# Attention plus expert FFN: unweighed downs with tokens on partitions, three unsplit first pairs, and reordered residues and loads

### Which function is being tuned?

```python
xn = layernorm(x)                                    # x: 4 x 512 x 128
# attention over channels, one head, on a second layernorm of xn
h = layernorm(xn) * norm_w + norm_b
q, k, v = split(h @ qkv_w.T + qkv_b)
w = softmax(einsum('ncq,nck->nqk', q, k * scale), axis=2)
s = einsum('nqk,nck->ncq', w, v) @ proj_w.T + proj_b + xn
# 16 experts of width 352, the best 8 of each token count
logits = xn @ router_w.T
dense_w = zeros(T, 16); dense_w[top8] = softmax(top8 logits)
hid = silu(einsum('th,efh->etf', xn, gate_w)) * einsum('th,efh->etf', xn, up_w)
out = einsum('te,eth->th', dense_w, einsum('etf,ehf->eth', hid, down_w))
x = x + s * silu(out)
```

### Which lines change?

For the 16 own pairs the down product uses the hidden rows as stationary side (128 tokens of them at a time) and the down weights as moving side, so the tokens come out on the partitions, unweighed, in one of two PSUM banks. VectorE multiplies them with the token's routing weight, a scalar for each partition, and adds them to `acc` in SBUF. At pair 18 a matmul with the identity turns `acc` into the PSUM halves to which the cross pairs' downs are added; the last four of these run half by half. GpSimd weighs only the cross pairs, so the routing patterns shrink from 20 to 4. Pairs 0 to 2 are multiplied whole in float32, without split. The residues are on GpSimd but for those of pairs 3, 19, 20 and 21. The router is one float32 product. The attention's inputs load after more of the weights, and its steps stand two pairs later. The rings of `up` banks shrink from 4 to 3.

```diff
-GATE_RING, UP_RING, S_RING = 2, 4, 5
+GATE_RING, UP_RING, DOWN_RING, S_RING = 2, 3, 2, 5
 W_RING = 10
 H_RING = 10
 AHEAD = 3
-LAG = 4
-POOL_LO = (1, 2, 5, 8, 11, 14, 17, 20)
-LONE_LOADS = 8
-WARM_UP, WARM_MID, WARM_END = 36, 3, 8
-
-BIAS, GRAM, KEYS, SCORES, MIX, FOLD, Z_T, OUT = 2, 5, 6, 7, 11, 12, 14, 16
+WHOLE = 3
+OWN_LAG, CROSS_LAG = 2, 4
+DVE_LO = (3, 19, 20, 21)
+WARM_UP, WARM_MID, WARM_END = 36, 3, 4
+
+OTHER, BIAS, DENSE_T, Z, GRAM, KEYS, SCORES, MIX, FOLD, Z_T, OUT = 3, 4, 5, 6, 7, 8, 9, 13, 14, 16, 18
 
...
+
+    def downs_after(n):
+        own = [n - OWN_LAG] if 0 <= n - OWN_LAG < E else []
+        return own + ([n - CROSS_LAG] if n - CROSS_LAG >= E else [])
+
+    LATE = range(PAIRS - CROSS_LAG, PAIRS)
...
         up_ps = [psum[:, GATE_RING + r, :] for r in range(UP_RING)]
-        ffn_ps, misc = psum[:, 6, 0:T], psum[:, 7, :]
-        bias_ps = psum[:, 6, :]
+        down_ps = [psum[:, GATE_RING + UP_RING + r, 0:T] for r in range(DOWN_RING)]
+        ffn_ps = [slot[:, 0:P] for slot in down_ps]
+        misc = psum[:, 7, :]
         x_ps = [up_ps[UP_RING - 1 - j][:, 0:P] for j in range(CH)]
 
         stage = sb("stage", [P, PAIRS, 3, 2, P])
@@ -67,7 +72,8 @@
...
 
-            def load_downs(i):
-                a, b = i * LONE_LOADS // 2, (i + 1) * LONE_LOADS // 2
-                sp.dma_start(stage[:, a:b, 2, :, :].rearrange("p c b m -> p c (b m)"), w_all[:, a:b, 4 * P:6 * P]
-                             ).then_inc(s_wdown[i], 16)
-
             sp.dma_start(x_sb[:, 0, :], x[:, 0, :]).then_inc(s_xown[0], 16)
             sp.dma_start(cut(stage, 0, (0, 1)), w_all[:, 0, 0:2 * P]).then_inc(s_wfirst[0], 16)
             sp.dma_start(cut(stage, 0, (1, 2)), w_all[:, 0, 2 * P:4 * P]).then_inc(s_wfirst[1], 16)
-            load_gate_up(1)
-            load_gate_up(2)
+            for c in range(1, WHOLE + 1):
+                load_gate_up(c)
+            sp.dma_start(stage[:, 0:WHOLE + 1, 2, :, :].rearrange("p c b m -> p c (b m)"),
+                         w_all[:, 0:WHOLE + 1, 4 * P:6 * P]).then_inc(s_wdown, 16)
+            load_pair(4)
             sp.dma_start(x_sb[:, CH:LT, :], x[:, CH:LT, :]).then_inc(s_xother, 16)
-            load_gate_up(3)
+            load_pair(5)
             sp.dma_start(col_sb[:, :], columns).then_inc(s_cols, 16)
             sp.dma_start(bqk_bc[:, :], bias_row.broadcast_to([P, 2 * D])).then_inc(s_bqk, 16)
-            load_gate_up(4)
-            load_downs(0)
-            for c in range(5, LONE_LOADS):
-                load_gate_up(c)
-            load_downs(1)
-            for c in range(LONE_LOADS, PAIRS):
+            for c in range(6, PAIRS):
                 load_pair(c)
             sp.dma_start(xT_sb[:, :], xT).then_inc(s_xT, 16)
             for k in range(2):
@@ -222,40 +230,75 @@
                 nc.tensor.matmul(dst, hi, pair[:, 1, :], start=False, stop=False)
...
+            def whole(dst, n, k):
+                for b in range(2):
+                    last = nc.tensor.matmul(dst[:, b * T:(b + 1) * T], stage[:, n, k, b, :], xnT[:, :], start=True,
+                                            stop=True)
+                return last
+
+            def split(dst, n, k):
+                w = n % W_RING
+                for b in range(2):
+                    last = product(dst[:, b * T:(b + 1) * T], w_hi[:, w, k, b, :], w_lo[:, w, k, b, :], x2)
+                return last
+
             def gate(n):
...
+                dst = gate_ps[n % GATE_RING]
+                if n < WHOLE:
+                    pe.wait_ge(s_wload[n] if n else s_wfirst[0], 16)
+                    whole(dst, n, 0).then_inc(s_gate, 1)
+                else:
+                    if n == WHOLE:
+                        pe.wait_ge(s_xlo, 1)
+                    wait_lo(pe, n, 1)
+                    split(dst, n, 0).then_inc(s_gate, 1)
 
...
-                wait_lo(pe, n)
...
+                if n < WHOLE:
+                    if n == 0:
+                        pe.wait_ge(s_wfirst[1], 16)
+                    whole(dst, n, 1).then_inc(s_up, 1)
+                else:
+                    wait_lo(pe, n)
+                    split(dst, n, 1).then_inc(s_up, 1)
+
+
+            def down_own(m):
+                pe.wait_ge(s_hid, m + 1)
+                if m == 0:
+                    pe.wait_ge(s_wdown, 16)
+                if m >= DOWN_RING:
+                    pe.wait_ge(s_acc, CH * (m - DOWN_RING + 1))
+                for j in range(CH):
+                    for b in range(2):
+                        last = nc.tensor.matmul(down_ps[m % DOWN_RING][:, j * P:(j + 1) * P],
+                                                h[:, m % H_RING, b * T + j * P:b * T + (j + 1) * P],
+                                                stage[:, m, 2, b, :], start=(b == 0), stop=(b == 1))
+                last.then_inc(s_down, 1)
+
+
+            def turn_acc():
+                pe.wait_ge(s_acc, CH * E)
+                for k in range(CH):
+                    nc.tensor.matmul(ffn_ps[k], acc[:, k, :], ident[:, :], start=True, stop=False)
+
+
+            def down_cross(m, k, stop=False):
+                pe.wait_ge(s_weigh, weighed(m, k))
                 for b in range(2):
-                    last = product(up_ps[n % UP_RING][:, b * T:(b + 1) * T], w_hi[:, w, 1, b, :], w_lo[:, w, 1, b, :],
-                                   x2)
-                last.then_inc(s_up, 1)
-
-            def down(m):
-                pe.wait_ge(s_weigh, m + 1)
-                if m < LONE_LOADS:
-                    pe.wait_ge(s_wdown[2 * m // LONE_LOADS], 16)
-                if m == 0:
-                    pe.wait_ge(s_biasc, 2)
-                for b in range(2):
-                    last = nc.tensor.matmul(ffn_ps, stage[:, m, 2, b, :], h[:, m % H_RING, b * T:(b + 1) * T],
-                                            start=(m == 0 and b == 0), stop=(m == PAIRS - 1 and b == 1))
-                last.then_inc(s_down, 1)
+                    last = nc.tensor.matmul(ffn_ps[k], stage[:, m, 2, b, :],
+                                            h[:, m % H_RING, b * T + k * P:b * T + (k + 1) * P],
+                                            start=False, stop=(stop and b == 1))
+                return last
 
             def keep_busy(k):
                 for _ in range(k):
-                    nc.tensor.matmul(bias_ps[:, 0:P], warm[:, :], warm[:, :], start=True, stop=True)
+                    nc.tensor.matmul(down_ps[1][:, 0:P], warm[:, :], warm[:, :], start=True, stop=True)
...
 
             def router():
-                pe.wait_ge(s_xlo, CH)
-                pe.wait_ge(s_rt, 2)
-                for j in range(CH):
-                    c = slice(j * P, (j + 1) * P)
-                    last = product(misc[:, j * E:(j + 1) * E], x2[:, 0, c], x2[:, 1, c], rt2)
+                pe.wait_ge(s_rtc, 16)
+                for j in range(CH):
+                    pe.wait_ge(s_xnT[j], 1)
+                    last = nc.tensor.matmul(misc[:, j * E:(j + 1) * E], xnT[:, half(j)], rt_raw[:, :], start=True,
+                                            stop=True)
                 last.then_inc(s_logit, 1)
 
...
+                pe.wait_ge(s_biasc, 2)
+                pe.wait_ge(s_wide, CH)
                 for j in range(CH):
                     last = nc.tensor.transpose(misc[:, j * P:(j + 1) * P],
...
             keep_busy(WARM_END)
             router()
-            for n in range(PAIRS + LAG):
-                if n < PAIRS:
-                    gate(n)
-                    up(n)
-                if n >= LAG:
-                    down(n - LAG)
-                if n == 1:
+            for n in range(PAIRS):
+                gate(n)
+                up(n)
+                for m in downs_after(n):
+                    if m < E:
+                        down_own(m)
+                    else:
+                        for k in range(CH):
+                            down_cross(m, k)
+                if n == DENSE_T:
                     dense_transpose()
+                if n == E + OWN_LAG:
+                    turn_acc()
                 if n == BIAS:
                     bias_products()
                 if n == GRAM:
@@ -354,18 +404,18 @@
                     transpose_z()
                 if n == OUT:
                     att_out()
+            for k in range(CH):
+                for m in LATE:
+                    last = down_cross(m, k, stop=(m == PAIRS - 1))
+                last.then_inc(s_ffn[k], 1)
 
         @block.scalar
...
-            split_hi(0, 0)
-            for k in range(CH):
-                act.wait_ge(s_xpose, k + 1)
-                nc.scalar.copy(x2[:, 0, half(k)], x_ps[k]).then_inc(s_xhi, 1)
-            split_hi(0, 1)
-            split_hi(1)
+            act.wait_ge(s_xpose, 1)
+            nc.scalar.copy(xnT[:, half(0)], x_ps[0]).then_inc(s_xnT[0], 1)
+            for j in range(CH):
+                act.wait_ge(s_xnT[j], 1)
+            nc.scalar.copy(x2[:, 0, :], xnT[:, :]).then_inc(s_xhi, 1)
```

(188 more changed lines are left out.)

20 lines of the change are left out of this document (8 added, 12 removed).

### What did one profiled run look like?

The page is one execution under the profiler, slowest core; times in us unless marked ns, Lnnn a source line. Parts: engine busy times, 40 slices in busy tenths (PEclk is TensorE's granted clock), DMA queues, the critical chain, the costliest instruction groups (busy, mean ns, idle before and its releaser), DMA issues.

```text
span 72.6 us, 1318 instructions; the slowest of 8 cores (71.5 to 72.6 us)
## 1 busy us (share of the span) xinstructions
PE 63.3 (87%) x439; PEld 58.4 (80%) x439; DVE 50.0 (69%) x130; ACT 32.7 (45%) x61; POOL 45.6 (63%) x47
## 2 busy tenths in 40 slices
PE   4968956998549999999999999999999999999900
PEld 4957855997249897989999999999999999998700
DVE  0357799999999949485029989993999497330050
ACT  0625696763603063609996382367336530330020
POOL 5030256699998099937912589999864999556000
PEclk9999999999985799999999999999999999999999
DMA  0957999999999999998100000000000000000002
GB/s 0 174 72 187 297 348 366 349 325 288 338 321 301 342 328 333 301 250 276 64 0 0 0 5 0 0 0 5 9 0 0 0 0 0 0 0 0 0 0 72
DMA packets 5670, 9.72 MB, mean 134 GB/s; under 512 B 672, under 2 KB 2848, under 8 KB 5664
## 3 DMA queue, kind: packets, MB, share of 16 engines
q1 hardware_dynamic: 5376, 9.57, 43.3%
q10 hardware_dynamic: 288, 0.07, 0.4%
HBM read 9.51 MB, written 0.13 MB: 133 GB/s over the span
## 4 chain that ended last, share of the span: by engine, by line
PE 66%; POOL 9%; DMA 8%; DVE 7%; issue 2%; SPq 2%; ACT 1%; DVEq 0%; POOLq 0%
PE psum L252 26%; PE psum L221 13%; PE psum L223 12%; PE psum L222 12%; DMA stage<-w_all 8%; POOL h L431 3%; POOL w_lo L169 2%; POOL r L454 2%; DVE wide L516 2%; DVE ex L508 2%; PE psum L298 1%; POOL rstd L434 1%; ACT w_hi L368 1%; DVE yT L594 1%; DVE yT L592 1%
## 5 line engine op out<-in xcount | busy, mean ns | idle before, releaser
L431 POOL TENSOR_TENSOR h<-h,route 128x512 f32<-128x512 f32 x22 | 29.5, 1351 | 11.2 <-DVE route L493 9.4
L221 PE MATMUL psum<-x,w_hi 128*128 128x256 f32 x88 | 28.1, 319 | 2.8 <-POOL w_lo L169 2.8
L223 PE MATMUL psum<-x,w_lo 128*128 128x256 f32 x88 | 25.4, 289 | 0.0
L222 PE MATMUL psum<-x,w_hi 128*128 128x256 f32 x88 | 25.4, 288 | 0.0
L486 DVE TENSOR_TENSOR h<-s_buf,psum 128x512 f32<-128x512 f32 x22 | 15.0, 680 | 11.6 <-PE psum L223 8.5
L252 PE MATMUL psum<-h,stage 128*128 128x256 f32 x88 | 22.6, 387 | 0.3 <-POOL h L431 0.3
L374 ACT ACTIVATE s_buf<-psum 128x512 f32<-128x512 f32 x22 | 13.2, 600 | 19.5 <-PE psum L223 19.5
L221 PEld LDWEIGHTS psum<-x,w_hi 128*128 128x128 f32 x88 | 17.2, 195 | 4.0 <-POOL w_lo L169 3.4
L252 PEld LDWEIGHTS psum<-h,stage 128*128 128x128 f32 x88 | 15.9, 196 | 2.1 <-POOL h L431 0.5
L222 PEld LDWEIGHTS psum<-x,w_hi 128*128 128x128 f32 x88 | 17.2, 196 | 0.3
L223 PEld LDWEIGHTS psum<-x,w_lo 128*128 128x128 f32 x88 | 17.3, 196 | 0.0
(11 more groups left out here) (96 smaller groups left out, 40.0 us busy)
## 6 DMA issues: line engine op xcount, KB each, us to landing
stage<-w_all SPq DMA_DIRECT2D x14, 384.0 KB, 14.0
stage<-w_all SPq DMA_DIRECT2D x7, 256.0 KB, 7.4
stage<-w_all SPq DMA_DIRECT2D x2, 512.0 KB, 8.9
col_sb<-columns SPq DMA_DIRECT2D x1, 322.0 KB, 7.3
stage<-w_all SPq DMA_DIRECT2D x2, 128.0 KB, 4.3
x_sb<-x SPq DMA_DIRECT2D x1, 128.0 KB, 6.4
bqk_bc<-bias_row SPq DMA_DIRECT2D x1, 128.0 KB, 7.2
xT_sb<-xT SPq DMA_DIRECT2D x1, 128.0 KB, 15.1
```

Source lines behind the costliest of these rows:

```text
L221: nc.tensor.matmul(dst, hi, pair[:, 0, :], start=True, stop=False)
L222: nc.tensor.matmul(dst, hi, pair[:, 1, :], start=False, stop=False)
L223: return nc.tensor.matmul(dst, lo, pair[:, 0, :], start=False, stop=True)
L431: nc.gpsimd.tensor_tensor(hn, hn, patterns(n), ALU.mult).then_inc(s_weigh, 1)
```

### How long did it take before?

| what | value |
| --- | --- |
| time, median of 3 runs | 74.15 us (73.68 to 74.22) |
| span of the profiled execution, slowest core | 72.6 us |
| TensorE matmul busy | 63.3 us (87%) |
| VectorE busy | 50.0 us (69%) |
| GpSimd busy | 45.6 us (63%) |
| ScalarE busy | 32.7 us (45%) |
| first gate product starts | 7.29 us |
| last down product ends | about 69.07 us |
| last multiply and last add of a half of the output | 0.29 and 0.29 us |

### What was expected?

The prediction took TensorE to bound the kernel, nearly gapless from 26 us. TensorE would end near 6.9 + 56.8 + 2 = 65.7, 3.4 us earlier; with -0.5 at the tail, -3.9 us gives 70.3 us, range 68.7 to 72.3.

### Did it help?

The kernel now needs 5.9% more time.

The changed kernel takes 78.92 us (median of 4 executions, 78.29 to 80.65) against 74.17 us for the kernel before (73.68 to 74.22). The ratio is 1.059, with a 95% interval of 1.054 to 1.064: it is slower by 5.9%. In two of the four executions individual cores stood apart from the rest in clock or span, and the ratio uses the other two.

A forecast was written before the change was run, and what follows sets the result against it.

The forecast's parts named there:

- The step that failed: TensorE's work after the change, added up as 56.8 us from 0.12 us fp32r matmuls and 0.87 us of downs a pair.
- The strongest way to a slower kernel: Pair 0's late hidden rows stop TensorE 3 us; z wait 2 us, lowered clock 2.5 more; end near 75.5; slower 0.04.
- The residues of the split weights: On GpSimd: own pairs' weighing moves off it, so residues no longer queue behind it; no separate size given.
- TensorE's stall of 1.8 us at pair 5: TensorE's wait at pair 5 should go once residues no longer queue on GpSimd; no separate size given.
- Downs in pieces of 128 columns: Own pairs' downs on TensorE: weight loads shouldn't slow them, as four Gram matmuls of that width ran 0.89 us.
- The first gate product: TensorE's start: the first gate begins some 0.4 us earlier without the x residue, near 6.9 us.
- 0.5 to 1 us was allowed: New waits of TensorE at start-up, about 0.5 to 1 us.
- the wait for `z`: At the Gram product TensorE waits about 1 us, because z comes at pair 6, only one pair before it.
- The tail: Kernel's end: the first output half is handled while TensorE finishes the second, -0.5 us.
- the 3.9 us of the sum: Whole kernel: TensorE ending 3.4 us earlier and the tail's -0.5 sum to -3.9 us.

### Why was the prediction wrong?

The forecast was 70.3 us, between 68.7 and 72.3, with 0.92 for faster; the kernel took 78.92 and is 5.9% slower.

**The main cause.** The change makes TensorE's start unbroken: the three first pairs' gate and up products, in float32, stand back to back from 6.3 to 11.7 us on the profiled core, and the work behind them follows without a gap. Then the granted clock falls from 1.00 to 0.81 on all eight cores of the profiled execution, on six of them between 11.3 and 11.8 us and on the other two at 13.1 and 13.3, and stays there to their ends at 74.4 to 76.4. The cause is shown by undoing: the same kernel with one wait added, which leaves TensorE idle for 1.3 us after the first of these pairs, keeps its clock at 1.00 and takes 73.00 us (72.66 to 73.24), 5.9 less than the changed kernel and 1.4% less than the kernel before, measured beside it at 74.04. It is shown by doing as well: the whole first pairs put alone into the kernel before made six of ten executions take 80.5 to 81.5 us, all with cores at 0.84, where the others took 74.1 to 74.2.

**What the clock costs.** With the clock fallen, an fp32r matmul takes 0.133 instead of 0.12 us and the down products of one of the pairs 0 to 15 take 1.07 instead of 0.89. For the 19 pairs that are still split into fp32r matmuls that is 19 x 12 x 0.0133 = 3.0 us, for those 16 pairs' downs 16 x 0.18 = 2.9, for the other six pairs' 1.1, together 7.0 us of TensorE's time before attention's small matmuls. The measured times bound it, as an estimate: 78.92 - 73.00 = 5.9 if the pause of 1.3 us costs nothing, 7.2 if it costs all of its length.

**The step that failed** is the one that took the speed of TensorE over from the kernel before: the forecast added up TensorE's work after the change (56.8 us) from 0.12 us for an fp32r matmul and 0.87 for a pair's downs, durations at clock 1.00, put no term for a lower clock under full load, and spoke of the clock only as something that idling lowers. The runs showed 0.133 and 1.07 us at clock 0.81, some 7 us in all. In this case filling the idle start lowered it. The strongest way to a slower kernel that the forecast named, late hidden rows and a long wait for `z` with a clock lowered by idling, did not happen: TensorE idled less than before. The forecast gave a slower kernel a chance of 0.04, and the slower kernel that it described would have come about in another way.

**The steps that held.** The residues of the split weights no longer queue behind the weighing on GpSimd, and TensorE's stall of 1.8 us at pair 5 is gone. Downs in pieces of 128 columns are not slowed by their weight loads (0.89 us for a pair at full clock, as much as the four Gram matmuls of that width took before). The first gate product starts at 6.3 us on the profiled core and at 6.3 to 7.0 on the eight, 6.9 forecast, and TensorE did not wait among the first three pairs, where 0.5 to 1 us was allowed. On the profiled core the wait for `z`, the attention's input to its Gram product, was 0.9 us at the low clock and 0.4 with the pause at the full one, 1 forecast. The tail gave 0.6 us, 0.5 forecast.

**A term that was missed, of smaller size.** The transpose of the routing weights now stands behind the attention bias: TensorE waits for the shift that ScalarE makes of it, 0.5 us on the profiled core of the changed kernel, 1.7 with one pause. In the run with one pause ScalarE had before it waited 3.7 us for a weight load, which landed at 19.47 us, while DMA moved only 142 GB/s from 14 to 18 us, between stretches at 270 and 343; why the load was late is not shown. So the gain at full clock is smaller than the 3.9 us of the sum too. With the pause it is 1.0 us (73.00 against the 74.04 of the kernel before beside it). Without the pause no run measured it for all cores; an estimate is 71.7 to 73.0 us, the lower end if the whole 1.3 us of the pause came off. On the profiled core it would not: its chain of waits ran over the late weight load and not over the pause. In the one execution of the changed kernel in which two cores kept their clock, these ended at 67.9 and 70.5 us, against 70.9 for the slowest core of the profiled execution with the pause.

**The rival that fell.** The new down products of pairs 0 to 15 multiply unweighed hidden rows, with none of the zeros that weighing made, and might have brought the clock down. Yet with the first three pairs split into fp32r parts again and these downs kept, the kernel took 73.16 us with no core below 0.97, and the kernel before without its zeros took 74.10 us, ratio 1.000. With the whole first pairs alone, and none of these downs, the clock did fall. In the changed kernel it fell before the first such down on five of the eight cores (on core 0 by 0.7 us).

**What stays open.** How much is due to float32 and how much to the close order: fp32r matmuls in the same order and of the same columns, but on other operands, brought the clock down on 4 of 32 core records (two of four executions), the float32 ones of the changed kernel on 30 of 32. The changed kernel itself was not run again beside the kernels with pauses; that the chips there have the fallen clock too is shown by the whole first pairs alone and by the fp32r start, which ran beside them. Why the fallen clock lasts to the end was not tried either; waits of 0.5 and 0.9 us at 21 and 28 us did not lift it. The pause was put in one place and with one length only, so neither is shown to be the least that will do.

### What carries over to other kernels?

A sum of durations taken at full clock holds only as long as the clock does. Where a change closes the gaps of TensorE at the start on all eight cores, as here with float32 products, read the granted clock first, and price the case in which it falls to 0.81 for the whole rest: here some 6 to 7 us, more than all that the change gained. If it has fallen, one short wait at the start may be worth more than the work that it delays; here 1.3 us of idle made the kernel 5.9 us faster.

### What did the runs show of the hardware?

- There is a level of TensorE's clock at 0.81 of full, beside 1.00 and the half clock that followed idling (0.50 from 22 to 24 us in the kernel before, after its stall, where an fp32r matmul took 0.21 us). At 0.81 a float32 down grows from 0.89 to 1.07 us, a factor of 1.20, but an fp32r matmul of 256 columns only from 0.12 to 0.133, a factor of 1.11.
- The fall comes to cores two by two: 0 and 1, 2 and 3, 4 and 5, 6 and 7. In 18 executions of the three kernels that had it, 12 of them with fallen cores, no pair was ever split, and one pair could have it while the other pair of the same die did not (cores 2 and 3 at 0.84, cores 0 and 1 at 1.00). In one execution of the changed kernel cores 6 and 7 escaped, and ended at 67.9 and 70.5 us while the others took 75.1 to 77.3. In its profiled execution cores 4 and 5 fell at 13.1 and 13.3 us and the other six at 11.3 to 11.8. The Trainium skill, "TensorE: Matmul & The Clock Gate", section "Seeing it yourself", says that the limiter takes the whole die; these runs differ from that, and the measurement decides.
- Steady work alone does not bring it: at 40 to 60 us the kernel before is busy 20.00 of 20 us, and so is the one with one pause, at clock 1.00. The runs that fell differ from these in their start.
- The outcome can change from one execution to the next with the same kernel, so a median over few executions may land on either side; the kernel before with only the whole first pairs took 74.1 us in some executions and 80.6 in others.
